# Expert stages on tiles of 256 tokens, with weights fetched only when a buffer's expert changes

### What is the reference?

```python
# L1 and L2: two experts for a token; L3: one, with a capacity
h = act(tokens @ W1[e] + b1[e])      # [n, 256] @ [256, 1024]
y = h @ W2[e] + b2[e]                # [n, 1024] @ [1024, 256]
out = out + combine[:, e:e + 1] * y
```

### What does the change do?

`TOK` becomes 256. `TILES` becomes 32 for L1, 32 for L2 and 20 for L3, 84 in all. The router writes one more small array, `fresh`, which is 1 for a tile whose expert differs from that of the tile two before it (the one that used the same buffer); the weight DMAs take it as a condition and are skipped where it is 0. Tokens, first weights and second weights get semaphores of their own. Tokens and first weights stay on SyncE's queue and are issued when the transposes and the first layer of the buffer's last tile are done, ahead of the output store; second weights and bias go to ScalarE's queue, between the activations of two tiles. The first layer's results rotate through four PSUM banks in place of two.

```diff
-TOK = 512
+TOK = 256
...
+                    st.then(dve.memset(fresh[:, 0:2], 1.0))
+                    st.then(dve.tensor_tensor(fresh[:, 2:tiles], owner[0:1, 2:tiles], owner[0:1, 0:tiles - 2], ALU.not_equal))
+                    st.then(dve.tensor_copy(S.fresh[:, 0:tiles], fresh))
...
+    hidden_bank = (0, 1, 4, 5)
+    def changed(eng, g):
+        return eng.value_load(S.fresh[0:1, bass.ds(g, 1)], min_val=0, max_val=1)
...
+                def tokens(g, q):
+                    sp.dma_start(X[q], rows(S.tokens, g)).then_inc(s_x[q], 16)
+                def first_weights(g, q):
                     e = owner(nc, S, sp, g)
+                    sp.dma_start(W1[q], w1[bass.ds(e * D, D), :].rearrange("(k p) n -> p k n", p=P),
+                                 bounds_check="skip_entire_dma", cond=changed(sp, g)).then_inc(s_w1[q], 16)
                 for q in range(2):
                     sp.sem_inc(s_store[q], 16)
-                    load(q, q)
+                    tokens(q, q)
+                    first_weights(q, q)
                 with sp.Fori(1, tiles // 2) as i:
                     for q in range(2):
-                        sp.wait_ge(s_yb, (i * 2 + q) * SUB)
-                        sp.dma_start(rows(S.outputs, i * 2 + q - 2), Y[q]).then_inc(s_store[q], 16)
-                        load(i * 2 + q, q)
+                        g = i * 2 + q
+                        sp.wait_ge(s_tr, g - 1)
+                        tokens(g, q)
+                        sp.wait_ge(s_h, (g - 1) * MT)
+                        sp.sem_inc(s_note, 1)
+                        first_weights(g, q)
+                        sp.wait_ge(s_yb, g * SUB)
+                        sp.dma_start(rows(S.outputs, g - 2), Y[q]).then_inc(s_store[q], 16)
...
                 def transposes(i, q):
-                    pe.wait_ge(s_w[q], i * 64 + 64)
+                    pe.wait_ge(s_x[q], i * 16 + 16)
...
                     pe.wait_ge(s_xT, g + 1)
+                    pe.wait_ge(s_w1[q], i * 16 + 16)
                     for m in range(MT):
                         pe.wait_ge(s_hT, g * MT + m + 1)
                         for k in range(KD):
-                            last = pe.matmul(ps[:, m % 2, :], W1[q][:, k, m * P:(m + 1) * P], xT[:, k, :],
+                            last = pe.matmul(ps[:, hidden_bank[m % 4], 0:TOK], W1[q][:, k, m * P:(m + 1) * P], xT[:, k, :],
                                              start=(k == 0), stop=(k == KD - 1))
...
-                    pe.wait_ge(s_hT, g * MT + MT + 2)
+                    pe.wait_ge(s_hT, g * MT + MT + 4)
+                    pe.wait_ge(s_w2[q], i * 32 + 32)
...
+                def second_weights(g, q):
+                    e, new = owner(nc, S, act, g), changed(act, g)
+                    act.dma_start(W2[q], w2[bass.ds(e * hidden, hidden), :].rearrange("(k p) n -> p k n", p=P),
+                                  bounds_check="skip_entire_dma", cond=new).then_inc(s_w2[q], 16)
+                    act.dma_start(B2[q], b2[:, bass.ds(e * D, D)],
+                                  bounds_check="skip_entire_dma", cond=new).then_inc(s_w2[q], 16)
+                def tile(i, q, more):
+                    g = i * 2 + q
+                    e = owner(nc, S, act, g)
+                    act.wait_ge(s_y, g * SUB + 1)
+                    for m in range(MT):
+                        act.wait_ge(s_h, g * MT + m + 1)
+                        act.activation(hT[:, m, :], ps[:, hidden_bank[m % 4], 0:TOK], func,
+                                       bias=cols(S.PRM, B1[layer] + e * MT + m, 1)).then_inc(s_hT, 1)
+                    if more:
+                        act.wait_ge(s_yb, g * SUB + SUB)
+                        act.sem_inc(s_turn, 1)
+                        second_weights(g + 1, 1 - q)
```

More of the change, by code:

```diff
@@ L1704, in route @@
     count, upto, owner = take(1, EXPERTS)[:, 0, :], take(1, EXPERTS)[:, 0, :], take(1, 32)[:, 0, 0:tiles]
-    counti = take(1, EXPERTS)[:, 0, :].bitcast(I32)
+    counti, fresh = take(1, EXPERTS)[:, 0, :].bitcast(I32), take(1, 32)[0:1, 0, 0:max(tiles, 2)]
     e3 = lambda ap: view3(ap, EXPERTS)
@@ L1916, in dispatched_experts @@
     ps = S.ps
+    hidden_bank = (0, 1, 4, 5)
     rows = lambda table, g: table[bass.ds(g * TOK, TOK), :].rearrange("(p n) d -> p (n d)", p=P)
+    def changed(eng, g):
+        return eng.value_load(S.fresh[0:1, bass.ds(g, 1)], min_val=0, max_val=1)
     with Phase(nc, f"{layer}tiles") as ph:
-        s_w = [ph.sem(f"weights_and_tokens_{q}") for q in range(2)]
+        s_x = [ph.sem(f"tokens_{q}") for q in range(2)]
+        s_w1 = [ph.sem(f"first_weights_{q}") for q in range(2)]
+        s_w2 = [ph.sem(f"second_weights_{q}") for q in range(2)]
         s_store = [ph.sem(f"outputs_stored_{q}") for q in range(2)]
@@ L1922, in dispatched_experts @@
             "tokens_transposed", "tokens_T", "hidden", "hidden_T", "outputs", "biased"))
+        s_note, s_turn = ph.sem("first_weights_free"), ph.sem("second_weights_free")
         with nc.Block() as block:
@@ L1925, in _ @@
             def _(sp):
-                def load(g, q):
+                def tokens(g, q):
+                    sp.dma_start(X[q], rows(S.tokens, g)).then_inc(s_x[q], 16)
+                def first_weights(g, q):
                     e = owner(nc, S, sp, g)
[L1928 to L1931, removed]
+                    sp.dma_start(W1[q], w1[bass.ds(e * D, D), :].rearrange("(k p) n -> p k n", p=P),
+                                 bounds_check="skip_entire_dma", cond=changed(sp, g)).then_inc(s_w1[q], 16)
                 for q in range(2):
                     sp.sem_inc(s_store[q], 16)
-                    load(q, q)
+                    tokens(q, q)
+                    first_weights(q, q)
                 with sp.Fori(1, tiles // 2) as i:
                     for q in range(2):
-                        sp.wait_ge(s_yb, (i * 2 + q) * SUB)
-                        sp.dma_start(rows(S.outputs, i * 2 + q - 2), Y[q]).then_inc(s_store[q], 16)
-                        load(i * 2 + q, q)
+                        g = i * 2 + q
[6 more added lines that the diff above has]
+                        sp.dma_start(rows(S.outputs, g - 2), Y[q]).then_inc(s_store[q], 16)
                 for q in range(2):
@@ L1990, in _ @@
             def _(act):
[L1991 to L2001, removed]
+                def second_weights(g, q):
[16 more added lines that the diff above has]
+                        second_weights(g + 1, 1 - q)
+                act.sem_inc(s_hT, 4)
+                for q in range(2):
+                    second_weights(q, q)
+                tile(0, 0, False)
+                tile(0, 1, True)
+                with act.Fori(1, tiles // 2 - 1) as i:
+                    tile(i, 0, True)
+                    tile(i, 1, True)
+                tile(tiles // 2 - 1, 0, True)
+                tile(tiles // 2 - 1, 1, False)
             @block.vector
@@ L2012, in tokens @@
                         if layer == "L1":
-                            last = dve.tensor_scalar(xT[:, k, :], ps[:, 6 + k, :], cols(S.PRM, LN_G + e * KD + k, 1),
+                            last = dve.tensor_scalar(xT[:, k, :], ps[:, 6 + k, 0:TOK], cols(S.PRM, LN_G + e * KD + k, 1),
                                                      cols(S.PRM, LN_B + e * KD + k, 1), ALU.mult, ALU.add)
                         else:
-                            last = dve.tensor_copy(xT[:, k, :], ps[:, 6 + k, :])
+                            last = dve.tensor_copy(xT[:, k, :], ps[:, 6 + k, 0:TOK])
                     last.then_inc(s_xT, 1)
@@ L2023, in tile @@
                         tokens(g + 1)
-                    dve.wait_ge(s_w[q], i * 64 + 64)
+                    dve.wait_ge(s_w2[q], i * 32 + 32)
                     dve.wait_ge(s_store[q], i * 16 + 16)
@@ L2181, in build @@
         S.slots, S.weights, S.owners = sb("slots", 2 * NB, I32), sb("weights", 2 * NB), sb("owners", 32, I32, 1)
+        S.fresh = sb("fresh", 32, I32, 1)
         S.stage, S.slots_d = sb("stage", BT * (RW + 1)), sb("slots_d", EB)
```

### Where does the old version spend its time?

One profiled execution on the slowest core, in us unless ns is written; L12 is line 12 of the kernel. 1 busy time (PEld: TensorE's weight loads), 2 busy tenths in 40 slices (PEclk: granted clock), 3 DMA queues, 4 the chain that ended last, 5 costly groups with the idle time before them and its releaser, 6 DMA issues. The chain is left out here.

```text
span 13441.1 us, 200236 instructions
## 1 busy us (share of the span) xinstructions
PE 9905.2 (74%) x44077; PEld 6197.7 (46%) x44078; DVE 6362.7 (47%) x16881; ACT 3691.0 (27%) x13921; POOL 5811.7 (43%) x7482
## 2 busy tenths in 40 slices
PE   7970288887810027764949999999988867969966
PEld 6860166655510013333635555555545544624444
DVE  7860177733410037772127777777766660110022
ACT  1110055521200013331215555555544431100011
POOL 4887688730057767771022323232357751010010
PEclk9999699998955556656975555555567768989978
DMA  3210012231000011132320000000023333234422
GB/s 124 77 57 4 13 42 79 93 112 49 10 8 3 3 20 50 50 45 72 110 65 1 1 1 1 1 1 1 1 63 100 100 62 114 101 114 139 133 79 91
DMA packets 713533, 736.58 MB, mean 55 GB/s; under 512 B 145797, under 2 KB 627770, under 8 KB 712146
## 3 DMA queue, kind: packets, MB, share of 16 engines
q1 hardware_dynamic: 556594, 528.65, 12.1%
q0 software_dynamic: 156832, 206.64, 7.2%
HBM read 581.94 MB, written 263.98 MB: 63 GB/s over the span
## 5 line engine op out<-in xcount | busy, mean ns | idle before, releaser
L492 POOL DMA_INDIRECT T<-node_rows,T x3328 | 3197.1, 961 | 969.9 <-issue 904.3
L1124 PE MATMUL ps<-T 128*128 128x264 f32 x1664 | 822.2, 633 | 1425.8 <-DVE T L1096 1420.7
L1124 PEld LDWEIGHTS ps<-T 128*128 128x128 f32 x1664 | 418.8, 287 | 1828.6 <-DVE T L1096 1828.4
L150 POOL DMA_INDIRECT edges_by_destination<-stage x782 | 1121.8, 1434 | 222.5 <-issue 221.3
L1235 DVE TENSOR_REDUCE T<-ps 128x8 f32<-128x1024 f32 x832 | 1018.9, 1225 | 402.3 <-PE ps L1307 402.3
L488 POOL CAST T<-rec_d 128x8 int32 x416 | 88.9, 214 | 2396.6 <-DVE T L1217 1665.9
L1307 PEld LDWEIGHTS ps<-T 8*128 8x128 bf16 x6656 | 635.9, 135 | 696.6 <-issue 696.6
L939 PE MATMUL ps<-T,H 128*128 128x512 f32 (+1 forms) x2100 | 816.4, 550 | 141.9 <-DMA T<-dense 141.9
L1290 PE MATMUL ps<-H,T 128*128 x1664 | 902.5, 645 | 0.3 <-issue 0.3
L1304 PE MATMUL ps<-T 128*128 128x512 bf16 x1664 | 880.2, 631 | 0.7 <-ACT T L1348 0.7
L808 POOL TENSOR_SCALAR CW<-iota,tab 128x128 f32<-128x128 f32 x1472 | 872.1, 614 | 4.6
(11 more groups left out here) (415 smaller groups left out, 18374.9 us busy)
## 6 DMA issues: line engine op xcount, KB each, us to landing
dense<-A SPq DMA_DIRECT2D x1472, 128.0 KB
T<-dense SPq DMA_DIRECT2D x600, 256.0 KB, 2.8
CW<-in_L_w SPq DMA_DIRECT2D x108, 1024.0 KB, 8.1
T<-node_rows,T POOLq DMA_INDIRECT x3328, 2.5
A<-key_rows SPq DMA_DIRECT2D x56, 896.0 KB
T<-tokens SPq DMA_DIRECT2D x54, 512.0 KB, 4.3
outputs<-A SPq DMA_DIRECT2D x54, 512.0 KB, 2.9
edges_by_destination<-stage POOLq DMA_INDIRECT x782, 2.1
```

Source lines behind the costliest of these rows:

```text
L150: pool.indirect_dma_start(table, bass.IndirectOffsetOnAxis(ap=slots[:, b:b + 1], axis=0), stage[:, b * width:(b + 1) * width], None).then_ ...
L492: pool.indirect_dma_start(G[:, b, :], None, table, bass.IndirectOffsetOnAxis(ap=IB[:, b:b + 1], axis=0)).then_inc(s_rows[b], 16)
L1124: pe.matmul(S.ps[:, b // 2 % 4, 0:AW], hot[:, b % 8, :], R[:, b % 8, :], start=(b % 2 == 0), stop=(b % 2 == 1)).then_inc(s_mm, 1)
```

### What were the times without the change?

| | before |
|---|---|
| time, median of 3 runs | 13439.64 us (13438.77 to 13439.71) |
| time of the profiled execution | 13442.93 us |
| its span | 13441.1 us |
| TensorE matmul, busy | 9905.2 us (74%) |
| VectorE, busy | 6362.7 us (47%) |
| ScalarE, busy | 3691.0 us (27%) |
| GpSimd, busy | 5811.7 us (43%) |
| first expert layer, TensorE (L1968) | 760.5 us |
| second expert layer, TensorE (L1978) | 760.1 us |

### What was expected?

The prediction took TensorE, at full clock in the stages, as the bound. From 13440 us it took 317 for the tiles and 15 for the starts and added 3 for the router: 13111 us, range 13075 to 13190.

### Did it help?

The kernel now needs 2.4% less time.

The changed kernel takes 13115.93 us (13104.73 to 13119.30, four runs) against 13439.67 us before (13438.77 to 13447.76): ratio 0.9756, 95% interval 0.9739 to 0.9773, about 324 us less. Its profiled execution took 13114.73 us, with a span of 13112.9 us.

What follows compares the result with a forecast made beforehand.

Steps and rivals of the forecast that it cites:

- fewer padded rows on the path: In the stages: 84 x 256 rows against 54 x 512 are the whole gain, 317 us less, all on the path.
- The tile's length: TensorE in the stages: a tile of 256 takes 14.93 us, two layers of 7.04 each and 0.85 between them.
- The starts of the stages: At each stage's start the transposes no longer wait for all weights: 5 us gained each, 15 in all.
- makes the halved tile possible: Weight transfers: skipping them saves no time by itself, since transfers hid before, but lets the tile be halved.
- the few waits at changes of expert: Where first and second weights arrive together, some waits of a few us may appear; the range holds them.
- the activation-table stall: A stall of 0.7 us in every other tile, counted in the 29.1 us a tile, should vanish behind four banks.
- the 3 us for the router's extra operations: Router: its three small operations cost about 1 us a stage, 3 us added to the total.
- The slower side: Conditional transfers or ScalarE's register loads and DMA issues hold each tile over 4 us: 361 us more, 13472; chance of slower 0.03.

### Why was the prediction right?

The forecast was 13111 us, in a range of 13075 to 13190; measured were 13115.9 us.

**Main cause, as forecast: fewer padded rows on the path.** Each expert's rows are padded to a whole number of tiles, and the number of tiles is fixed: 84 tiles of 256 rows are 21504, 54 of 512 are 27648. TensorE was the limit in these stages, at a granted clock of 1.00 and with gaps of 0.3 to 0.4 us. The number of rows carries the gain: with everything else of the change kept and 108 tiles of 256 worked through, as many rows as before, the kernel took 13472.9 us, above the 13436.6 of the kernel before on that chip. The rows left out are worth 359 us in the stages; finer tiles, less what the starts and the stall give, take 30 of them back, which leaves the 329 measured.

**The tile's length held.** Forecast were two layers of 7.04 us and 0.85 us between them, 14.93 us; the trace shows 14.91 and 14.81, with 7.07 and 7.17 us for the layers, whose ends overlap what follows. The stages shrank by 329.0 us, where the forecast said 317 for the tiles and 15 for the starts. The tiles gave 312.

**The starts of the stages held.** The forecast took 15 us for weights that no longer hold the first transposes. From the first token load to the first matmul of the first layer the traces show 15.9, 13.6 and 13.9 us before and 8.5, 9.3 and 8.9 after: 16.7 us. The transposes begin 24.6 us earlier in sum, but the first layer then waits 15.3 us for its weights. A part of this is the smaller first tile: the change with tiles of 512 kept has starts shorter by 12.3 us, and took 13422.0 us against 13434.6.

**Wrong: that skipping the weights "makes the halved tile possible".** With all weights fetched for each tile the changed kernel took 13113.8 us, the same, and no tile inside a stage waited for weights in either; the few waits at changes of expert that the forecast allowed for did not come. Enough to make it possible is that each consumer waits only for what it reads. Tiles of 256 in the old order, where transposes waited for tokens, both weights and bias together, took 13492.5 us, above the 13434.6 of before. Separate semaphores alone, with late issue, one queue and every weight fetched, brought that to 13130.4 us. The reason is a deadline: in this order loads are issued when the tile two back is done, and the transposes come one first layer later. That was 14 us and became 7, while the last of five transfers (a store, tokens, two weight arrays, the bias) lands about 10 us after that point. With separate semaphores the transposes wait for their tokens only, which land 2.7 us after their issue. The first layer comes a whole tile, 15 us, after the loads may start, so its weights need no earlier issue. The Trainium skill, "DMA: Bandwidth & Descriptors", section "Why a DMA increments its semaphore by 16 and not by 1", says "One semaphore per in-flight slot, not one per stream", for the correctness of the count. The joint semaphore, one for each buffer and waited for to its full count, agrees with that. What the split was worth here is time: 362 us, the waits and the lower clock after them together.

**Wrong: where the activation-table stall comes from.** The forecast had a stall of 0.7 us "in every other tile", in which TensorE waits for ScalarE to load an activation table, vanish behind four PSUM banks. Only L1's stage, with GELU, had table loads, ten of 1.28 us, one in each round of ScalarE's loop. In L2's and L3's stages every tile of 512 took 28.76 us, so the 29.1 that the forecast charged for each of 54 tiles was about 12 us too much in sum; 14.93 in place of a mean of 14.86 for 84 tiles was 6 us too much on the other side, and the two errors cancel in part, which is luck. After the change there is one table load in L1's stage:

```profile
L2029 ACT ACT_TABLE_LOAD  x1: 1283/1283/1283, 6251.7 to 6251.7; - x1
```

The change writes ScalarE's first two tiles ahead of the loop, and the load went there:

```diff
+                tile(0, 0, False)
+                tile(0, 1, True)
+                with act.Fori(1, tiles // 2 - 1) as i:
```

It was not the four banks: the changed kernel with two banks also has one load, and tiles of 256 in the old loop have sixteen. That the tiles ahead of the loop are the reason is argued from the programs and was not tried alone. The four banks bring something else: with two, a first layer takes 7.29 us in place of 7.07 and the kernel 13126.2 us. The stall in the kernel before was ten times 0.71, 7 us in all.

**Too small to tell:** the 3 us for the router's extra operations. Outside the stages the spans differ by 0.8 us.

**The slower side did not occur.** The forecast's rival was over 4 us a tile from conditional transfers and ScalarE's issues. The trace shows a skipped issue at about 0.1 us and a real one at about 0.4, in the 8.3 us that ScalarE is idle between the activations of two tiles.

**The second queue did not pay at the starts.** At the three starts the changed kernel waits 15.3 us for first weights; with separate semaphores, late issue and one queue it was 6.3. That both weight arrays are in flight at once on two queues is the likely reason, and was not tried alone.

### What carries over to other kernels?

Where a fixed number of padded tiles sets the work, a smaller tile pays in rows; price it by tiles times the length of a tile, and then ask of each transfer whether its consumer still comes late enough, since the time between issue and need shrinks with the tile. Let every consumer wait for its own transfer: a joint semaphore ties the earliest consumer to the last load, and here it turned a gain of 306 us into a loss of 58. A mechanism that looks like the heart of a change (here conditional fetches, early issue and a second queue) may be worth next to nothing while transfers hide. And a finer tile costs a little for each row: here two tiles of 256 took 29.7 us and one of 512 took 28.8.

### What was not expected of the hardware?

- Short waits can cost twice. In tiles of 256 with the joint wait, two waits of 3.3 and 3.6 us on a load were followed by second layers of 8.7 us at a mean clock of 0.81, about 3 us of it at 1.2 GHz in place of 2.4 (granted clock 0.50); after a wait of 2.0 us it took 7.07 us at 1.00. The length of the wait does not decide it alone: waits of 2.2 us were followed by either, and in all 57 of 78 waits by a slow layer. That added 98 us to 290 us of waiting. The Trainium skill, "TensorE: Matmul & The Clock Gate", section "HAM oscillation — how this bites in real kernels", describes waits on DMA in a loop that make each burst of matmuls begin at the lower clock. This trace agrees in part: with the 0.81, but for 57 bursts of 78, and the one after the wait of 3.3 us had 0.95 in its first microsecond before it fell to 0.50.
- A skipped transfer moves nothing, yet the profile page's "HBM read" still counts it: 642.49 MB with and without skipping. The queues' own bytes show what was moved: 440.82 + 53.09 MB with skipping, 481.72 + 99.10 MB without; the rates in L1's stage, 123 against 186 GB/s, go with them. The difference of 86.9 MB is 39 refills of 2.23 MB, so 45 of 84 were made.

The two queues' lines of the changed kernel, which show it:

```profile
q1 hardware_dynamic: 498850, 440.82, 10.5%
...
q10 hardware_dynamic: 53280, 53.09, 1.3%
...
HBM read 642.49 MB, written 255.59 MB: 68 GB/s over the span
```
